# A new order of the work in one turn of a software-pipelined graph-attention and S5 kernel

## The edit

In a turn, TensorE now begins with the first quarter of MLP up, and its second quarter stands between the features and the condition part. The S5 input products stand between the queries of the two directions, S5's output before the first scores and its transposes directly behind them. The transposes of the second layer norm stand between the second and the third quarter of MLP down, where they stood between the two halves of the attention's last product; the MLP's output transposes change places with the second half of that product. ScalarE, VectorE and GpSimd name their steps in an order to match: VectorE's residual of the attention is last in a turn, both special cases of the last full turn are gone, and the statistics that they held stand at the head of the S5-and-MLP turn. GpSimd's first rstd moves to the head of a turn. No step is changed inside.

```diff
@@ -477,17 +477,17 @@
                     .then_inc(gdu_ready, 1)
 
             def turn(un, ua, ub, uc):
+                rstd_of(ub, 0)
                 take_s5_params(ub)
-                take_mlp_params(ub)
-                take_gate(uc)
                 label_weights(ua)
                 key_blocks(ua)
-                rstd_of(ub, 0)
+                take_gate(uc)
                 skip_term(ub)
+                take_mlp_params(ub)
                 value_blocks(ua)
+                rstd_of(ub, 1)
                 probabilities(ua, 0)
                 probabilities(ua, 1)
-                rstd_of(ub, 1)
                 if un is not None:
                     x_parts(un)
 
@@ -661,25 +661,26 @@
                 act.activation(y2_kept[:], y2[:], ACT.Copy).then_inc(y2_copied, 1)
 
             def turn(un, ua, ub, uc):
+                gelus(uc, 0)
                 features_high(ua)
-                gelus(uc, 0)
+                s5_input(ub)
                 gelus(uc, 1)
+                gelus(uc, 2)
                 queries(ua, 0)
-                s5_input(ub)
+                keep_y2(uc)
                 queries(ua, 1)
-                gelus(uc, 2)
                 additive(ua)
-                keep_y2(uc)
                 gelus(uc, 3)
                 exponentials(ua, 0)
                 if un is not None:
                     label_float(un)
+                exponentials(ua, 1)
+                if un is not None:
                     tokens_high(un)
-                exponentials(ua, 1)
+                mlp_input(ub)
                 transposed(ua, 0)
                 mlp_output(uc)
                 transposed(ua, 1)
-                mlp_input(ub)
                 load_gelu_table(ub)
 
             def turn_bc(ub, uc):
@@ -961,33 +962,33 @@
                     .then_inc(vo_spread, 1)
 
             def turn(un, ua, ub, uc):
+                mlp_up(uc, 0)
                 rowsums(ua)
                 features(ua)
-                mlp_up(uc, 0)
+                mlp_up(uc, 1)
                 condition_part(ua)
-                mlp_up(uc, 1)
-                queries(ua, 0)
-                queries(ua, 1)
                 ln_transposes(ub, 0)
                 mlp_up(uc, 2)
+                queries(ua, 0)
+                s5_in(ub)
+                queries(ua, 1)
+                mlp_up(uc, 3)
                 additive(ua)
-                s5_in(ub)
-                mlp_up(uc, 3)
+                s5_out(ub)
                 scores(ua, 0)
-                s5_out(ub)
+                s5_transposes(ub)
                 scores(ua, 1)
-                s5_transposes(ub)
                 mlp_down(uc, 0, ua)
                 mlp_down(uc, 1, ua)
                 own_features(ua)
+                ln_transposes(ub, 1)
+                mlp_down(uc, 2, ua)
                 prob_transposes(ua, 0)
-                mlp_down(uc, 2, ua)
                 mlp_down(uc, 3, ua)
                 prob_transposes(ua, 1)
                 attend(ua, 0)
-                ln_transposes(ub, 1)
+                mlp_transposes(uc)
                 attend(ua, 1)
-                mlp_transposes(uc)
 
             def turn_bc(ub, uc):
                 mlp_up(uc, 0)
@@ -1268,39 +1269,34 @@
                 dve.tensor_tensor(res[:], bank(B7, NT, F), y2_kept[:], ALU.add).then_inc(res_ready, 1)
 
             def turn(un, ua, ub, uc):
-                nonzero(ua)
                 statistics(ub, 0)
-                aggregate(ub, 0, lambda: features_low(ua))
+                aggregate(ub, 0, lambda: nonzero(ua))
+                normalize(ub, 0)
                 gelu_low(uc, 0)
-                normalize(ub, 0)
+                features_low(ua)
                 label_biases(ua)
                 gelu_low(uc, 1)
+                gelu_low(uc, 2)
                 scan(ub)
-                gelu_low(uc, 2)
+                if un is not None:
+                    label_counts(un)
+                gated(ub)
                 shift(ua, 0)
-                gated(ub)
-                sums(ua, 0)
-                shift(ua, 1)
-                gelu_low(uc, 3)
                 s5_residual(ub)
                 statistics(ub, 1)
-                aggregate(ub, 1, lambda: sums(ua, 1))
+                aggregate(ub, 1, lambda: gelu_low(uc, 3))
+                shift(ua, 1)
+                sums(ua, 0)
                 normalize(ub, 1)
-                if un is not None:
-                    label_counts(un)
-                if un is None:
-                    mlp_high(ub)
-                    mlp_low(ub)
-                    residual(ua)
-                    statistics(ua, 0)
-                    aggregate(ua, 0, lambda: None)
-                else:
-                    residual(ua)
-                    mlp_high(ub)
-                    mlp_low(ub)
+                sums(ua, 1)
+                mlp_high(ub)
+                mlp_low(ub)
                 result(uc)
+                residual(ua)
 
             def turn_bc(ub, uc):
+                statistics(ub, 0)
+                aggregate(ub, 0, lambda: None)
                 normalize(ub, 0)
                 gelu_low(uc, 0)
                 scan(ub)
```

## What the kernel has to compute

```python
# graph attention
row_zero = x.sum(-1) == 0
sf = concat([x, where(row_zero, 0, q)]) @ W_self.T + b_self
out = sf
for d in range(2):                      # adjacency, and its transpose
    cond = A[d].sum(-1); vb = A[d] @ w_bias + b_bias
    aff = q_d(sf) . k_d(sf[:20]) / 4    # 16 heads, 20 keys
    w = softmax(where(cond > 0, aff, NEG) + vb)
    out += (w @ sf[:20]) @ Wout[d] + bout[d]
y = x + relu(out)
# S5
u = layernorm(y) * (1 + scale_a) + shift_a
xs = linear_scan(Lam_bar, u @ B_bar)
y2 = y + gate_a * (2 * real(xs @ C) + D * u)
# MLP
m = (layernorm(y2) * (1 + scale_c) + shift_c) * (1 + scale_ff) + shift_ff
return y2 + gate_ff * (gelu(m @ W1 + b1) @ W2 + b2)
```

## Baseline

| | us |
|---|---|
| median of 3 runs | 316.0 |
| span of the profiled execution | 311.6 |
| PE busy, of the span | 279.9 (90%) |
| DVE busy | 217.1 (70%) |
| ACT busy | 166.1 (53%) |
| POOL busy | 115.6 (37%) |
| one turn in the middle, from MLP up to MLP up (115.74 to 148.15 on the chain of waits) | 32.4 |
| PE busy from 133 to 165 us, of 32 | 30.05 |
| one cast `m_h` in the last turn (chain, 274.09) | 0.29 |
| one low part `gl_l` (L1263, mean) | 0.687 |
| sums: reduce and reciprocal (DVE timeline, 136.52) | 0.82 and 0.35 |
| normalize, two tiles: at 120.57 and at 140.33 | 0.74 and 1.67 |
| waits of PE for `sf_l` (L777), six in all | 1.8 |

### One profiled run, no edit

The page is one execution under the profiler, slowest core; times in us unless marked ns, Lnnn a source line. Parts: engine busy times, 40 slices in busy tenths (PEclk is TensorE's granted clock), DMA queues, the critical chain, the costliest instruction groups (busy, mean ns, idle before and its releaser), DMA issues.

```text
span 311.6 us, 5688 instructions
## 1 busy us (share of the span) xinstructions
PE 279.9 (90%) x2036; PEld 262.5 (84%) x2036; DVE 217.1 (70%) x412; ACT 166.1 (53%) x296; POOL 115.6 (37%) x200
## 2 busy tenths in 40 slices
PE   2798998969699979997999989997999799979895
PEld 1697697869699979997999879997999799969794
DVE  1557876988869686768778776956696769557540
ACT  2263545816387437834684558452774384447271
POOL 5782357363430542146123712172314441321100
PEclk9999958979999999999999999997999999999999
DMA  6994203002100040004000410032000200000001
GB/s 185 427 405 169 89 15 115 1 2 91 34 2 0 2 126 34 0 0 125 34 0 0 108 51 0 0 83 76 0 0 0 67 2 0 2 34 1 2 34 36
DMA packets 9120, 18.33 MB, mean 59 GB/s; under 512 B 1169, under 2 KB 5521, under 8 KB 8722
## 3 DMA queue, kind: packets, MB, share of 16 engines
q1 hardware_dynamic: 8240, 17.19, 16.3%
q10 hardware_dynamic: 866, 0.95, 0.9%
HBM read 16.04 MB, written 2.10 MB: 58 GB/s over the span
## 4 chain that ended last, share of the span: by engine, by line
PE 70%; DVE 14%; POOL 6%; issue 4%; ACT 3%; DMA 1%; DVEq 0%; POOLq 0%; SPq 0%
PE ps L777 12%; PE ps L778 11%; PE ps L779 11%; PE ps L874 6%; DVE m_h L1253 5%; PE ps L902 5%; PE ps L838 5%; PE ps L894 5%; PE ps L851 3%; PE ps L886 3%; POOL sc L408 2%; PE ps L836 1%; DVE sf_l L1155 1%; PE ps L1020 1%; ACT sf_h L595 1%
## 5 line engine op out<-in xcount | busy, mean ns | idle before, releaser
L777 PE MATMUL ps<-m_h,w_h 128*128 128x256 f32 x128 | 38.9, 304 | 10.9 <-DVE m_l L1258 10.9
L443 POOL TENSOR_TENSOR soft<-soft,srec 128x640 f32<-128x640 f32 x16 | 20.4, 1276 | 74.9 <-DVE srec L1194 74.9
L777 PE MATMUL ps<-gl_h,w_h 128*128 128x256 f32 x128 | 37.5, 293 | 0.0
L778 PE MATMUL ps<-m_l,w_h 128*128 128x256 f32 x128 | 36.4, 284 | 0.0
L779 PE MATMUL ps<-m_h,w_l 128*128 128x256 f32 x128 | 36.3, 284 | 0.0
L779 PE MATMUL ps<-gl_h,w_l 128*128 128x256 f32 x128 | 36.2, 283 | 0.0
L778 PE MATMUL ps<-gl_l,w_h 128*128 128x256 f32 x128 | 36.2, 282 | 0.0
L777 PEld LDWEIGHTS ps<-m_h,w_h 128*128 128x128 f32 x128 | 24.7, 193 | 12.3 <-DVE m_h L1253 11.5
L641 ACT ACTIVATE late<-ps,small 128x256 f32<-128x256 f32 x64 | 26.7, 473 | 7.1 <-PE ps L779 7.1
L1263 DVE TENSOR_TENSOR gl_l<-late,gl_h 128x512 fp32r<-128x512 f32 x32 | 21.9, 687 | 10.3 <-ACT gl_h L644 10.3
L874 PE MATMUL ps<-vbd,pT 120*128 120x96 f32 (+1 forms) x192 | 25.5, 289 | 0.0
(11 more groups left out here) (239 smaller groups left out, 831.5 us busy)
## 6 DMA issues: line engine op xcount, KB each, us to landing
adj<-in_adj SPq DMA_DIRECT2D x8, 440.0 KB, 3.6
xT<-in_xT SPq DMA_DIRECT2D x8, 256.0 KB, 2.7
late<-in_wmod SPq DMA_DIRECT2D x1, 2048.0 KB, 14.8
x<-in_x SPq DMA_DIRECT2D x8, 256.0 KB, 3.3
stage<-in_w SPq DMA_DIRECT2D x2, 1024.0 KB, 6.0
out<-res SPq DMA_DIRECT2D x8, 256.0 KB, 2.1
const<-in_const SPq DMA_DIRECT2D x1, 688.0 KB, 9.9
stage<-in_wk SPq DMA_DIRECT2D x1, 512.0 KB, 7.8
```

What stands on the lines that cost most here:

```text
L443: pool.tensor_tensor(soft[:, t], soft[:, t], srec[:, t].unsqueeze(2).broadcast_to([P, D * H, M]), ALU.mult).then_inc(probs_ready, 1)
L777: pe.matmul(out, wh, xh, start=first, stop=False, skip_group_check=True)
L778: pe.matmul(out, wh, xl, start=False, stop=False, skip_group_check=True)
```

## Expected

The prediction took TensorE to bound the kernel, about 30 us of work in a 32.4 us turn. Its terms, 1.8 + 1.2 - 2.1 = +0.9 us a turn over six turns, added about 5.4 us: 321 us, range 305 to 334.

## Measured

The edit cost 9.4% of the run time.

| | before | after |
|---|---|---|
| median of the timed runs, us | 316.47 (5 runs) | 347.27 (5 runs) |
| ratio after to before, 95% interval | | 1.094 (1.084 to 1.104) |
| span of the profiled execution, us | 311.6 | 345.5 |
| one turn in the middle, us | 32.45 | 37.70 |
| TensorE busy in that turn, us | 30.46 | 33.78 |

The kernel became 9.4% slower. One turn grew by 5.25 us, and six such turns make 31.5 us, about the whole difference of the medians (30.8 us).

A forecast was written before the change was run, and what follows sets the result against it.

The forecast's parts named there:

- The sum: Per turn: 1.8 us and 1.2 us of new TensorE waits less 2.1 us saved, +0.9 us; over six turns about +5.4 us.
- The wait for the MLP input's split, and a short one for the low features: TensorE's waits before MLP up and for the low features (0.3 us) leave the path, saving about 2.1 us a turn.
- VectorE's chain behind the first scores: Some 7.5 us on VectorE before the second transposes, against 5.6 us of TensorE work: TensorE waits about 1.8 us.
- The first normalize: On VectorE, starting as GpSimd begins weighing and key blocks; if held, first transposes wait up to 2.4 us; 1.2 taken.
- The way to the other side: First normalize slips ahead of GpSimd, work behind first scores overlaps better: 0.6 us wait a turn, 307 us; faster by over 2%: 0.29.

## Afterwards

### Why the prediction was wrong

The prediction gave 321 us, with 305 to 334 to hold it; the kernel took 347.27 us. The main cause: TensorE's waits moved to two places in a turn, and behind both the granted clock fell to half in every turn. A turn grew by 5.25 us. Of that, 3.32 us are the same matmuls at the lower clock (33.78 us busy instead of 30.46) and 1.93 us are more idle time. The sum had no term for the clock.

- **The wait for the MLP input's split, and a short one for the low features, leave the path, about 2.1 us a turn: right.** The wait for the split was 10.9 us in seven and is 2.2 us in one, that of the first turn, where nothing stands ahead of MLP up any more. The 0.3 us for the low features was a mean over six waits, one of them 1.0 us and ahead of the loop; in a turn it was 0.16, so about 1.95 us left the path.
- **VectorE's chain behind the first scores makes TensorE wait about 1.8 us: the number was right, in part by luck.** At the own features and the second layer norm's transposes it waited 0.63 + 0.24 + 0.84 = 1.71 us. But the last 0.84 us is the second normalize held by GpSimd's scaling of the probabilities: its second tile took 1.36 us instead of 0.41, and the sum had counted this normalize as undisturbed. Without that, the wait would have been about 0.87 us, an estimate from the trace; no run moved the scaling. The chain took 8.2 us where 7.5 had been counted (139.54 to 147.77), and TensorE had about 6.5 us of work beside it where 5.6 had been counted; the two errors cancelled. With 1.45 us more of TensorE's work ahead of these waits, the kernel took 329.09 us and 0.73 us of them was left, that for the held tile.
- **The first normalize may be held by GpSimd's label weighing and key blocks, taken as 1.2 us, half of the most: the mechanism was right, the size was off.** TensorE waited 1.24 + 0.84 = 2.08 us, near the most of 2.4. Half was a guess between "held" and "not held", but the profile before had already shown such a collision: the casts of the MLP input took 2.81 us while the same two GpSimd blocks ran. Here too each of the two tiles ended behind one of the blocks, 2.13 and 1.35 us instead of 0.41. With GpSimd's rstd moved behind these blocks, nothing else changed, the kernel took 325.33 us.
- **The sum is 1.8 + 1.2 - 2.1 = +0.9 us a turn: this step failed.** It added up waits and put the price of TensorE's matmuls as unchanged, without a reason. A turn grew by 5.25 us: 1.93 us of it idle time (3.92 against 1.99) and 3.32 us of busy time with the same matmuls. The busy part is the half clock: about 3.6 us behind the first wait and 3 us behind the second run at 0.5, which costs half of 6.6. With useless matmuls put into the waits, VectorE's first normalize was held as long as in the changed kernel, the clock stayed at 1.00, and the time fell from 347.27 to 332.23 us.
- **A warning stood in the profile before.** Its wait of about 1.8 us before MLP up was followed by full clock in most turns, but in one of them (at 212.93) by 0.50, and that turn took 33.60 us instead of 32.4. The windows view before, three turns (stretch, its length, busy us and count of PE, PEld, DVE, ACT, POOL; granted clock; DMA share; GB/s):

```profile
115.70:148.15 32.45, 30.46 (x236) 29.20 (x237) 24.51 (x46) 18.78 (x34) 11.70 (x16) 1.00 0.13 38
148.15:180.50 32.35, 30.41 (x236) 29.13 (x237) 24.44 (x46) 18.78 (x34) 11.70 (x16) 1.00 0.13 38
...
212.90:246.50 33.60, 31.93 (x236) 30.67 (x236) 24.31 (x46) 18.79 (x34) 11.67 (x16) 0.95 0.05 16
```

The same view after shows the loss in every turn:

```profile
126.80:164.50 37.70, 33.78 (x237) 32.13 (x237) 28.00 (x46) 19.12 (x34) 11.73 (x16) 0.91 0.10 33
164.50:202.10 37.60, 33.68 (x237) 32.03 (x237) 27.95 (x46) 19.13 (x34) 11.73 (x16) 0.91 0.11 33
```

- **The way to the other side, a turn that waits for only 0.6 us, 307 us: not this order, but close to another.** With GpSimd's rstd moved and one quarter of MLP down put ahead of the second transposes, TensorE was idle 0.9 us a turn and the kernel took 312.34 us, 0.990 of before (0.979 to 1.0005).

What stays open is why a wait of about 2 us is followed by the half clock in one turn and not in another. With only a quarter of MLP down put ahead of the second transposes, the waits at the first transposes were the same from turn to turn, 1.24 and 0.83 us. Behind them the matmuls ran at 0.50 in one turn (124 to 127 us) and at 1.00 in the next (159 to 162.5 us). No run here separates the two cases.

### What to carry to other kernels

When a new order moves a wait of TensorE, price it twice: the idle time, and the work behind it at half clock; here the second was the larger part (3.3 of 5.25 us). Look for one turn of the old trace in which the clock fell behind a wait of that length: a price that one turn in six paid before, every turn can pay after. Look also at what GpSimd does in the moment that a cast or a scale of VectorE from SBUF to SBUF becomes ready: once GpSimd has signalled the small step that VectorE waits for, it goes on with its own list, and a long instruction that it starts then held the VectorE one to its end here. Put GpSimd's long blocks ahead of that small step, if their own inputs are there (347.27 to 325.33 us here).

### What the runs showed of the hardware

- TensorE's clock fell behind waits broken by a little work: 1.24 us of idle time, 0.44 us of transposes and 0.84 us of idle time were followed by a granted clock of 0.51 over the next 3.2 us. In the kernel before, one wait of 1.79 us at 148.15 was followed by 1.00, and one of 1.80 us at 212.93 by 0.50.
- Matmuls whose result is thrown away held the clock at 1.00 and made the kernel 15 us faster, though TensorE did more.
- VectorE's scale of 128x256 f32 takes 0.41 us alone, and 2.13 and 1.35 us when GpSimd runs instructions of 1.92 and 1.31 us back to back: one tile ended behind each of the two. Beside a GpSimd instruction of 1.28 us, a tile took 1.36 us.
